# A gated network in 1024-token chunks with two-bank PSUM slots, and its last scaling and residual sum moved to ScalarE and GpSimd

### What does this kernel compute?

```python
def _L0_ffn_ref(x, ...):                      # x: [4, 1024, 512] after _layernorm
    w_gu = _dequant_fp4(gate_up_packed, gate_up_scales, 128)     # [2*1408, 512]
    w_down = _dequant_fp4(down_packed, down_scales, 128)         # [512, 1408]
    gate, up = split(einsum('bsh,oh->bso', x, w_gu))
    h = silu(gate) * up                                          # [4, 1024, 1408]
    y = einsum('bsi,hi->bsh', h, w_down)                         # [4, 1024, 512]
    rms = sqrt(mean(y * y, axis=-1, keepdims=True) + 1e-6)
    return y / rms
x = x + _L0_ffn_ref(_layernorm(x), ...)
```

### What does the change do?

The gated network takes 4 chunks (batches) of 1024 tokens. A use of the PSUM ring is now a slot of two banks (four slots), its product is four matmuls (two halves by two parts), and every operation of the other engines takes 1024 tokens instead of 512. Buffers of gate, up and h are two deep, were three. The sums are made in place. The gate and up products alternate in pairs, the down products follow two tiles behind, and this list is unrolled over all 44 tiles where it was a loop. `finish` on VectorE becomes `normalise` on ScalarE and `add_residual` on GpSimd. The square roots are taken for pairs of row tiles. The token loads go by group of channels into six slots.

```diff
-    first = gate_up(0) + gate_up(1) + gate_up(2) + start
-    body = shared + gate_up(0) + down(FI - 2) + gate_up(1) + down(FI - 1) + gate_up(2) + back + start
-    last = shared + down(FI - 2) + down(FI - 1) + back
+    for n in range(TILES_F + LAG_F):          # 44 tiles, LAG_F = 2
+        if n < TILES_F:
+            uses += [("gate_up", n, m) for m in range(2 * GROUPS)]
+        if n >= LAG_F:
+            done = n - LAG_F
+            if done % FI == 0 and done:
+                uses += [("y", done // FI - 1, q) for q in range(Y_PAIRS)]
+            uses += [("down", done, j) for j in range(KT)]
+    return uses + [("y", BATCH - 1, q) for q in range(Y_PAIRS)]
...
+SQUARE_AT = ((3, 0), (3, 1), (3, 3), (3, 5), (3, 7), (4, 1), (4, 3), (4, 5))
+RMS_AT = ((3, 5), (4, 1), (4, 4), (5, 0))
+NORMALISE_AT = ((4, 1), (4, 5), (5, 1), (5, 3), (5, 5), (6, 1), (6, 3), (6, 5))
+RESIDUAL_AT = ((4, 4), (4, 7), (5, 2), (5, 4), (5, 6), (6, 2), (6, 4), (6, 6))
...
-    BANKS = 8
-    SLOTS = 3
+    SLOTS = 4
+    WHICH = (0, 0, 1, 1, 0, 0, 1, 1)
+    GROUP = (0, 1, 0, 1, 2, 3, 2, 3)
-        psum = ctx.enter_context(nc.psum_tensor("ffn_psum", [P, BANKS, NC], f32))
+        psum = ctx.enter_context(nc.psum_tensor("ffn_psum", [P, SLOTS, 2, NC], f32))
...
-                nc.vector.scalar_tensor_tensor(y[:, r, :], y[:, r, :], inv_rms[:, r:r + 1], residual[:, r, :],
-                                               ALU.mult, ALU.add).then_inc(out_ready, 1)
+            def normalise(c, r):
+                act.wait_ge(inv_rms_ready, c * Y_PAIRS + r // 2 + 1)
+                nc.scalar.activation(y[:, r, :], y[:, r, :], ACT.Copy, scale=inv_rms[:, c % 2, r:r + 1]
+                                     ).then_inc(normalised, 1)
+            def add_residual(c, r):
+                t = c * ST + r
+                pool.wait_ge(normalised, t + 1)
+                pool.wait_ge(residual_loaded[t % 4], 16 * (t // 4 + 1))
+                nc.gpsimd.tensor_tensor(y[:, r, :], y[:, r, :], residual[:, t % 4, :], ALU.add).then_inc(out_ready, 1)
...
+                    if m == 5:
+                        wait_emptied(pool, use)
+                        nc.gpsimd.tensor_tensor(gate_a[:, n % 2], gate_a[:, n % 2], gate_b[:, n % 2], ALU.add
+                                                ).then_inc(gate_sum_ready, 1)
+                    if m == 7:
+                        wait_emptied(pool, use)
+                        nc.gpsimd.tensor_tensor(up_a[:, n % 2], up_a[:, n % 2], up_b[:, n % 2], ALU.add
+                                                ).then_inc(up_sum_ready, 1)
...
+                    if n == TILES_F - 2 and j == KT - 1:
+                        round_h(TILES_F - 1)
+                if use[0] == "y":
+                    copy_y(use[1], use[2])
+                    if use[1] == BATCH - 1:
+                        square_y(use[1], 2 * use[2])
+                        square_y(use[1], 2 * use[2] + 1)
+            for r in range(ST):
+                normalise(BATCH - 1, r)
...
+                    for half in range(2):
                         for part in range(2):
+                            last = nc.tensor.matmul(psum[:, bank, half, :], w[:, i, WHICH[m] * KT + k, :],
+                                                    x_parts[:, x_slot(n, k), part, half * NC:(half + 1) * NC],
+                                                    start=part == 0, stop=part == 1)
```

More of the change, by code:

```diff
@@ L1109, in ffn_uses @@
 def ffn_uses():
[L1115 to L1120, removed]
-    first = gate_up(0) + gate_up(1) + gate_up(2) + start
-    body = shared + gate_up(0) + down(FI - 2) + gate_up(1) + down(FI - 1) + gate_up(2) + back + start
-    last = shared + down(FI - 2) + down(FI - 1) + back
-    return first, body, last
+    uses = []
+    for n in range(TILES_F + LAG_F):
[7 more added lines that the diff above has]
+    return uses + [("y", BATCH - 1, q) for q in range(Y_PAIRS)]
 def build_ffn(nc, x1_scratch, x_parts_scratch, ffn_values, ident, consts_of, minus_half, out, values_stored):
@@ L1176, in build_ffn @@
         inv_rms_ready = sem("inv_rms_ready")
+        normalised = sem("normalised")
         out_ready = sem("out_ready")
-        y_free = sem("y_free")
-        out_stored = sem("out_stored")
+        out_stored = [sem(f"out_stored{r}") for r in range(ST)]
         block = ctx.enter_context(nc.Block(name="ffn"))
[L1182 to L1250, removed]
+        def done(use):
+            return ring.number[use] + 1
@@ new lines, in wait_emptied, with added, on_gpsimd, x_slot @@
+        def wait_emptied(eng, use):
+            eng.wait_ge(emptied[ring.bank[use]], ring.turn[use] + 1)
+        def added(n, j):
+            return (n // FI * (FI - 1) + n % FI - 1) * 2 + j // 2 + 1
+        def on_gpsimd(j):
+            return j % 2 == 1
+        def x_slot(n, k):
+            return (n // FI * KT + k) % X_SLOTS
+        def group_scale(n, m):
+            return consts_of["gu"](GROUP[m], n % FI + FI * WHICH[m])
+        def part_of(n, m):
+            if WHICH[m]:
+                return up_a[:, n % 2] if m < 4 else up_b[:, n % 2]
+            return (gate_a if m < 4 else gate_b)[:, n % 2]
@@ L1267, in load_residual @@
[L1267 to L1276, removed]
-            def load_w(i):
-                sp.dma_start(w[:, i].rearrange("p k n -> p (k n)").bitcast(f32),
-                             ffn_values[i]).then_inc(w_loaded[i], 16)
+            def load_w(i):
+                sp.dma_start(w[:, i].rearrange("p k n -> p (k n)").bitcast(f32), ffn_values[i]).then_inc(w_loaded[i], 16)
@@ new lines, in load_x, with load_residual @@
+            def load_x(c, k):
+                use = c * KT + k
+                s = use % X_SLOTS
+                if use >= X_SLOTS:
+                    before = use - X_SLOTS
+                    last = ("gate_up", before // KT * FI + FI - 1, (2, 3, 6, 7)[before % KT])
+                    sp.wait_ge(products_done, done(last))
+                sp.dma_start(x_parts[:, s].bitcast(f32), x_parts_scratch[c][:, :, k, :]).then_inc(x_loaded[s], 16)
+            def load_residual(c, r):
+                t = c * ST + r
+                if t >= 4:
+                    sp.wait_ge(out_ready, t - 4 + 1)
+                sp.dma_start(residual[:, t % 4, :], x1_scratch[t]).then_inc(residual_loaded[t % 4], 16)
@@ L1299, in _ @@
-            store(BODIES - 1)
-            load_residual(BODIES)
-            store(BODIES)
+            for c in range(BATCH):
+                if c + 1 < BATCH:
+                    for k in range(KT):
+                        load_x(c + 1, k)
+                for r in range(4):
+                    load_residual(c, r)
+                for r in range(ST):
+                    store(c, r)
+                    if r + 4 < ST:
+                        load_residual(c, r + 4)
+            for r in range(ST):
+                sp.wait_ge(out_stored[r], 16 * BATCH)
@@ new lines, in add_residual @@
+            def add_residual(c, r):
+                t = c * ST + r
+                pool.wait_ge(normalised, t + 1)
+                pool.wait_ge(residual_loaded[t % 4], 16 * (t // 4 + 1))
+                nc.gpsimd.tensor_tensor(y[:, r, :], y[:, r, :], residual[:, t % 4, :], ALU.add).then_inc(out_ready, 1)
+            for use in uses:
+                if use[0] == "gate_up":
+                    _, n, m = use
+                    if m == 5:
[6 more added lines that the diff above has]
+                                                ).then_inc(up_sum_ready, 1)
+                    if n // FI and (n % FI, m) in RMS_AT:
+                        inverse_rms(n // FI - 1, 2 * RMS_AT.index((n % FI, m)))
+                    if n // FI and (n % FI, m) in RESIDUAL_AT:
+                        add_residual(n // FI - 1, RESIDUAL_AT.index((n % FI, m)))
+                if use[0] == "down":
+                    _, n, j = use
+                    if on_gpsimd(j) and n % FI:
+                        wait_emptied(pool, use)
+                        if n % FI > 1:
+                            pool.wait_ge(y_added, added(n - 1, j))
+                        nc.gpsimd.tensor_tensor(yT[:, j, :], yT[:, j, :], down_part[:, added(n, j) % DOWN_SLOTS],
+                                                ALU.add).then_inc(y_added, 1)
@@ new lines, in copy_y @@
+            def copy_y(c, q):
+                use = ("y", c, q)
+                act.wait_ge(products_done, done(use))
+                for r in (2 * q, 2 * q + 1):
+                    if c:
+                        act.wait_ge(out_stored[r], 16 * c)
+                nc.scalar.activation(y[:, 2 * q:2 * q + 2, :], psum[:, ring.bank[use]], ACT.Copy
+                                     ).then_inc(emptied[ring.bank[use]], 1)
+            for use in uses:
+                bank = ring.bank[use]
+                if use[0] == "gate_up":
+                    _, n, m = use
+                    if m % 2 == 0:
+                        if m == 0 and n >= 2:
+                            act.wait_ge(h_ready, n - 2 + 1)
```

(128 more changed lines are left out.)

292 lines of the change are left out of this document (69 added, 223 removed).

### Where does the old version spend its time?

One profiled execution on the slowest core, in us unless ns is written; L12 is line 12 of the kernel. 1 busy time (PEld: TensorE's weight loads), 2 busy tenths in 40 slices (PEclk: granted clock), 3 DMA queues, 4 the chain that ended last, 5 costly groups with the idle time before them and its releaser, 6 DMA issues. The chain is left out here.

```text
span 1841.0 us, 22699 instructions
## 1 busy us (share of the span) xinstructions
PE 1651.9 (90%) x6342; PEld 849.7 (46%) x6342; DVE 1327.5 (72%) x1653; ACT 1106.2 (60%) x1555; POOL 1147.4 (62%) x710
## 2 busy tenths in 40 slices
PE   2999989999989998989998998749999999999995
PEld 1433333333333333433333332227766666667663
DVE  6268775676685566775566777428899998998996
ACT  2257664445674454765445765217878778778774
POOL 0037664564655554655555568508898898988985
PEclk8999999999999999999999998779999999999997
DMA  8201010023120023210012110164120211201101
GB/s 292 80 23 36 18 58 18 18 86 98 35 64 24 19 64 98 58 64 7 12 52 87 41 35 12 47 214 202 47 92 11 80 46 51 85 23 68 46 11 57
DMA packets 82400, 114.11 MB, mean 62 GB/s; under 512 B 11778, under 2 KB 45066, under 8 KB 81418
## 3 DMA queue, kind: packets, MB, share of 16 engines
q1 hardware_dynamic: 82314, 113.07, 18.3%
HBM read 70.59 MB, written 42.33 MB: 61 GB/s over the span
## 5 line engine op out<-in xcount | busy, mean ns | idle before, releaser
L591 POOL TENSOR_TENSOR part_sum<-part_sum,probs 128x1024 f32<-128x1024 f32 x192 | 453.9, 2364 | 241.8 <-ACT probs L700 229.0
L696 ACT ACTIVATE probs<-score_psum 128x1024 f32<-128x1024 f32 x256 | 249.3, 1023 | 272.1 <-PE score_psum L1046 269.1
L1495 PE MATMUL ffn_psum<-x_parts,w 128*128 (+1 forms) x1408 | 361.0, 401 | 34.7 <-DMA x_parts<-x_parts_scratch 14.3
L825 DVE TENSOR_TENSOR probs<-probs,max_psum 128x1024 f32<-128x1024 f32 x256 | 299.1, 1209 | 59.6 <-PE max_psum L1064 49.0
L1316 POOL TENSOR_TENSOR gate_up_sum<-part 128x512 f32<-128x512 f32 x176 | 269.3, 1532 | 96.4 <-DVE part L1436 95.6
L1495 PEld LDWEIGHTS ffn_psum<-x_parts,w 128*128 128x128 f32 x1408 | 257.8, 189 | 124.3 <-DVE part L1436 25.7
L814 DVE TENSOR_TENSOR run_max<-score_psum,run_max 128x1024 f32<-128x1024 f32 x192 | 234.6, 1222 | 97.9 <-ACT probs L696 90.7
L700 ACT ACTIVATE probs<-probs 128x1024 f32<-128x1024 f32 x256 | 262.1, 1060 | 57.4 <-DVE probs L825 54.1
L1046 PE MATMUL score_psum<-qT,kT 64*128 64x512 f32 x1024 | 266.2, 636 | 31.1 <-DVE run_max L814 27.8
L1436 DVE SCALAR_TENSOR_TENSOR part<-ffn_psum,consts,part 128x512 f32<-128x512 f32 x352 | 248.0, 740 | 52.0 <-ACT part L1351 25.8
L1002 PE MATMUL general_psum<-probs,v 128*64 128x512 f32 x1024 | 239.0, 609 | 14.0 <-DVE x_out L858 8.1
(11 more groups left out here) (98 smaller groups left out, 1767.8 us busy)
## 6 DMA issues: line engine op xcount, KB each, us to landing
x_parts_scratch<-x_parts SPq DMA_DIRECT2D x64, 256.0 KB, 2.8
x_parts<-x_parts_scratch SPq DMA_DIRECT2D x7, 2048.0 KB, 7.8
x_in<-in_L_attn_x_dram SPq DMA_DIRECT2D x48, 256.0 KB, 2.7
ffn_values<-stage SPq DMA_DIRECT2D x33, 256.0 KB, 3.5
w<-ffn_values SPq DMA_DIRECT2D x11, 768.0 KB, 14.5
residual<-in_L_attn_x_dram SPq DMA_DIRECT2D x32, 256.0 KB, 3.3
x_scratch<-x_out SPq DMA_DIRECT2D x32, 256.0 KB, 2.6
residual<-x_scratch SPq DMA_DIRECT2D x8, 1024.0 KB, 5.3
```

Of the source, the lines that this page charges most:

```text
L591: nc.gpsimd.tensor_tensor(part_sum[:], part_sum[:], probs[:, c % 2, t], ALU.add).then_inc(part_sum_step, 1)
L696: nc.scalar.activation(probs[:, c % 2, t], score_psum[:, g % 2], ACT.Copy).then_inc(raw_done, 1)
L825: nc.vector.tensor_tensor(probs[:, c % 2, t], probs[:, c % 2, t], max_psum[:], ALU.add).then_inc(add_done, 1)
L1495: last = nc.tensor.matmul(psum[:, bank, :], w[:, i, which * KT + k, :], x_part(ph.chunk_of(use), part, k), start=part == 0, stop=part == 1)
```

### How long did it take before?

| what | value |
|---|---|
| time, median of 3 | 1847.82 us (1847.46 to 1850.72) |
| the profiled execution's own time | 1843.07 us |
| its span | 1841.0 us |
| first TensorE record of the gated network | in 1230 to 1245 us (26 matmuls there, granted clock 0.61; 0 in 1215 to 1230) |
| 1330 to 1841 us: PE, DVE, ACT, POOL busy | 457.2, 462.8, 381.2, 437.1 of 511 us |
| 1393 to 1456 us: PE, DVE, ACT, POOL busy | 59.7, 58.7, 48.6, 54.3 of 63 us |
| tail: the last h_low ends; the last transposes start; the last `finish` ends | 1823.2; 1828.0; 1838.6 us |
| one square of a row tile (128x512) and its sum's read on ACT | 0.62 to 0.65 and 0.19 to 0.22 us |

### What happened to the run time?

The kernel now needs 3.1% more time.

| | before | changed |
|---|---|---|
| time, median | 1847.75 us | 1905.3 us |
| ratio, 95% interval | | 1.0309 (1.0291 to 1.0327) |
| span of the profiled execution | 1841.0 us | 1902.7 us |
| first gate/up product of the network starts | 1235.1 us | 1237.9 us |
| last gate/up product of the network ends | 1810.2 us | 1848.3 us |

The kernel became 57.6 us slower. The two spans differ by 61.7 us, as the profiled execution of the kernel before was a quick one (1843.07 us against its median of 1847.75). Of these, 3 us lie ahead of the gated network, 35 in its body (first to last gate/up product: 575.1 and 610.4 us) and 24 in the tail behind it. "Plain" are the tiles of a batch that carry no squares, square roots or residual sums; their length is the distance between two h operations on VectorE.

The account below looks back on a forecast made before the run. TensorE was to become the bound: 41 tiles of 11.6 us, three gate/up parts of 7.6 and 15 of overload make 514 us from 1238, ending at 1752; a tail of about 48 gives 1800. Predicted 1802 us, range 1774 to 1835.

Parts of the forecast that it names:

- The tile: Gated network, per 1024 tokens: VectorE falls from 12.8 to 10.7 us, so TensorE bounds the tile at 11.3 to 11.6.
- Perhaps 1 us in which h and h_low wait beside a GpSimd sum: VectorE in each 1024-token tile: these waits, as in the kernel before, add perhaps 1 us to its 10.7 us.
- The strongest way to the other side: In each tile, h and h_low wait for whole GpSimd operations: 14.5 us, ending near 1900 us; chance of slower 0.10.
- One GpSimd sum of 2.36 us instead of two of 1.5: GpSimd in each 1024-token tile: one wider operation of 2.36 us replaces two of 1.5; GpSimd has 9.5 us plus residual sums.
- the 1.2 to 1.5 that I forecast: Gain per 1024-token tile in the gated network: from VectorE's 12.8 us to TensorE's bound of 11.3 to 11.6.
- The tiles with squares and residual sums overload ScalarE and GpSimd by 15 us: Gated network's body: such tiles overload these engines by some 5 us a batch, 15 together, added to the TensorE-bound tiles.
- the 58 that I forecast: End of the gated network's body: the last gate/up product ends at 1752 us instead of 1810.
- The tail, 31 us before, about 48 after: Behind the last gate/up product: longer operations, eight row tiles squared on ScalarE (11 us), then scaled and added (about 14).

### Why was the prediction wrong?

The measured outcome is 1905.3 us, 57.6 slower than 1847.75; I forecast 1802 us with 87% for faster. The main cause: in the changed kernel VectorE does h_low (the low part of h, the product of gate and up) ahead of the two down evictions, and the PSUM ring has four slots. The slot for a tile's first gate product is one of those that VectorE empties after h_low, so nearly every tile opens with TensorE waiting for VectorE, then VectorE waiting 1.31 us for TensorE and ScalarE; and in this rhythm h and h_low meet GpSimd's sums at the worst time. Putting h_low behind the down evictions, and nothing else, brought the changed kernel from 1905.3 to 1850.2 us and its plain tile from 14.0 to 11.7 us. Its tail stays 24 us longer than before, and a body 19 us shorter than before nearly pays for that.

- **The tile: VectorE needs 10.7 us, so TensorE becomes the bound at 11.3 to 11.6 us.** This step failed. A plain tile took 14.0 us. The operations' own lengths were right: 1.28 us per eviction (1.20 from start to start), and 1.22 for h and for h_low with no sum beside them. What I added up were busy times; what I left out was their order. I never followed a tile around the engines to see who frees the slot that starts the next one. That is the idle 1.31 us.
- **Perhaps 1 us in which h and h_low wait beside a GpSimd sum.** Mis-sized: 1.9 us for h and 1.0 for h_low in a plain tile, 2.9 together. I scaled an average from the kernel before, but such waits follow from when VectorE arrives, and that repeats exactly in every plain tile. With h_low moved they were 0.8 and 0.7. With the roles of the down products swapped (ScalarE takes 0 and 2 out, VectorE 1 and 3) they were 0.7 and 0.9, and the kernel took 1844.3 us.
- **The strongest way to the other side** was that each of these two operations waits for a whole sum: 14.5 us per tile, near 1900 us. Measured were 14.0 and 1905.3, so its figures came close, in part by luck: 1.5 us of the 14.0 are idle time that it does not have. With GpSimd's sums cut from 1024 to 8 tokens the changed kernel took 1815.5 us; but the same cut brought the kernel before to 1765.0 us. The sums and the waits for them cost both kernels nearly the same (89.8 and 82.8 us), and do not by themselves explain why one is slower than the other. The buffers two deep, which I had named for it, are not seen to be the cause: the kernel with h_low moved kept them.
- **One GpSimd sum of 2.36 us instead of two of 1.5.** The 2.36 was right (2.40), the gain was not. 1.5 us was an average with waits in it; a sum of 512 tokens alone takes 1.27 to 1.30 us, so that a wider sum saves 0.2 us and not 0.65. GpSimd's four sums (4 x 2.38) and the two operations that can't run beside them (2 x 1.1) come to 11.7 us, which is the plain tile of both repaired forms (h_low moved; down roles swapped), against 2 x 6.22 before. So even without the loop the change has 0.8 us per tile to win and not the 1.2 to 1.5 that I forecast.
- **The slots.** Half as many, in the kernel before, cost 16 us alone (1863.8), and h_low ahead of the down evictions there gained about 5 us alone (1842.1), in its tail; both gave 1931.0 us. This supports that the two act together. It is no copy of the changed kernel, as most of that loss fell into the tiles with the last scaling, and some of it came from a lower TensorE clock. How the changed kernel's 35 us in the body divide between the loop and the waits stays open, since each of three edits (h_low moved, down roles swapped, short sums) takes the plain tile to 11.7 us and changes both.
- **The tiles with squares and residual sums overload ScalarE and GpSimd by 15 us.** Mis-sized against the tile that it was added to. In the changed kernel the six tiles in which a batch is finished (16.3, 13.6, 16.7, 13.7, 14.0 and 12.9 us) are only 3 us longer than six plain ones, three times over; a plain tile of 14.0 us leaves GpSimd 3.5 us idle. With h_low moved and a plain tile of 11.7 us they cost 48 us in three batches (44 with the down roles swapped): GpSimd stands idle for 10.3 us ahead of them and is then busy for 58.4 of 59 us. The kernel before has 33 us of this kind (4.7 in each of seven chunks). Shorter plain tiles win about 33 us over the 44 tiles and these lose 15 of them, so that with h_low moved the last gate/up product came only 17 us earlier than before, and not the 58 that I forecast. Moving the last scaling off VectorE was a gain: with it back there in all batches the kernel took 1920.7 us, 15.4 more.
- **The tail, 31 us before, about 48 after.** The direction was right, the size short: 54.4 us, of which the hand-over of row tiles between ScalarE and GpSimd behind the last square is 17.6 for eight row tiles where VectorE had needed 6.5 for four. With the last batch's scaling back on VectorE the kernel took 1899.4 us, 5.9 less; half its row tiles then waited for residual loads. The longer tail is why the repaired forms (1850.2 with h_low moved, 1844.3 with the down roles swapped) end near the kernel before though their body is shorter.

### What carries over to other kernels?

A sum of busy times gives a floor, not a tile time: follow one tile around the engines and ask which operation frees the buffer that starts the next one, and what stands ahead of it in its engine's queue. When buffers become wider and fewer, an order of operations that run-ahead had hidden can come onto the path, so with few slots put operations that free a slot ahead of those that don't. Time in which an engine idles in every tile also hides the extra work of some tiles: a shorter tile brings that work onto the path. Take a GpSimd sum's length from a place where nothing waits, and count it together with VectorE's operations on two SBUF inputs, as one queue.

### What was not expected of the hardware?

- VectorE's operations with one input in PSUM kept 1.28 us beside GpSimd sums, those with two inputs in SBUF ran only between them. The waiting is in whole instructions, so at 1024 tokens one wait lasted up to 2.2 us, and a GpSimd sum behind such an operation takes 3.37 instead of 2.4.
- In the kernel of 512 tokens, half the slots (+0.8%) and h_low ahead of the down evictions (-0.3%) came to +4.6% together.
- TensorE can lose its clock through waits that are short each. In that kernel with both edits, with 2 us of idle time at the start of every few tiles its granted clock was 0.93 over 120 us, and between 0.87 and 1.00 in stretches of 40 us of the body; with four slots alone it was 1.00 there.

The waiting also takes in a VectorE operation with one input in SBUF, on two numbers a partition. In the changed kernel's timeline it ends with the first of two sums:

```profile
1439.97 4.77 POOL L1291 TENSOR_TENSOR yT<-yT,down_part 128x1024 f32<-128x1024 f32 x2
...
1440.09 2.31 DVE L1399 TENSOR_SCALAR mean_square<-square_sum 128x2 f32<-128x2 f32 x1
```

With the sums cut to 8 tokens all 16 of these took 0.15 to 0.17 us; in the changed kernel six of the 16 took 2.3.
